# Graph layer with routed experts: expert rows accumulated into the output by indirect DMA, against plain writes to two places per node and a pair sum

## The chip, the cores and the metric

One core of one Trainium2 chip runs the whole kernel as a single program. The metric is the device time of that program in microseconds (us), lower is better. The engines are called PE (TensorE, matmuls), DVE (VectorE), ACT (ScalarE), POOL (GpSimd) and SP (SyncE, which here only issues DMAs).

## What is computed

Nodes have 256 features; there are 6,250 nodes (padded to 49 blocks of 128) and 100,000 edges, sorted by destination. Two residual layers follow each other. The first is a mean over incoming edges, the second a feed-forward layer with 8 experts of which each node uses its two best.

```python
f = layernorm(x)
agg = segment_sum(f[src], dst); deg = segment_sum(1, dst)
x1 = x + f @ W_self + (agg / max(deg, 1)) @ W_neigh + b
xn = layernorm(layernorm(x1)) * gamma + beta
top2, w = top_k(xn @ Wr + br, 2), softmax of the two
out = x1 + sum over the two experts e of w_e * (gelu(xn @ W1[e] + b1[e]) @ W2[e] + b2[e])
```

## The kernel before, in words

**Edges.** The sorted edges are cut into 196 groups of 512. For each group `gather` (L578) lets POOL issue four indirect DMAs (L584), each of 128 rows of the normalised feature table, into a ring of four groups; it waits until PE has summed the group four earlier. DVE builds one-hot masks (`one_hots`, L1118), PE multiplies masks and rows (`group`, L828), and DVE adds the sums to `agg` in SBUF (`add_sums`, L1177).

**Blocks.** When all edges of a block of 128 nodes are in (blocks go from the last node to the first), `turn_sums`, `product`, `x1_sums`, `normal`, `router`, `choose`, `place` and `slots` give x1 of the block, its normalised rows, the two experts of each node and a place in each expert's list. `store_x1` (L435) writes x1 to `out`, and `scatter_rows` (L587, L592) lets POOL write each normalised row, with its share and its node number behind it, to the two places in the DRAM table `expert_rows`. Four of the blocks (0, 3, 6, 9) and the last one are not scattered: all eight experts are run on them ("dense"), summed in SBUF (`early_sum`, `dense_sum`).

**Tiles.** Whenever enough blocks are placed, DVE hands out tiles of 128 rows of one expert (`hand_out`; 13 lists, 95 tiles). SP loads the expert's W1 and the tile (`load_w1_of`, `load_rows`), PE turns the rows and runs the two products (L904, L930), DVE adds b2 and multiplies by the share (`weighted`, L1303 and L1305), and `add_rows` (L603) lets POOL issue an indirect DMA with `compute_op=ALU.add` (L606) that adds the 128 results to the rows of `out` named by the node numbers. As a node's two results may be in flight at once, each such DMA waits until the one before has landed:

```python
hold(S.y_added, 16 * j)
hold(S.y_set, j + 1)
pool.indirect_dma_start(out, ..., y_out[...][:, :], None, compute_op=ALU.add).then_inc(S.y_added, 16)
```

**Order.** `plan` (L49) works out ahead for every step the slot in which it comes; every engine then walks the same slots `t` of 0 to END in a loop of its own (POOL's at L621, DVE's at L1352). A slot holds one edge group for t < 196, so a slot's POOL work is four gathers, then scatters, then `add_rows`. There is no barrier between slots: each engine runs through its own list and waits on semaphores alone. The list is in order, so what is behind a wait waits too. After the last group come the tiles that are left and the dense last block, whose eight experts (L954, L965, L1338, L1344, L1348) end the program with a store.

Of the kernel before, what the change touches and what calls it, by code (L numbers as in the profile page):

```python
# [6 lines left out]
P = 128  # L7
# [13 lines left out]
XF = 3  # L21
XP = 6
XR = 10
XW = 3
XY = 6
CONSTS = 18
RAW = 4
DENSE_BLOCKS = (0, 3, 6, 9)
DENSE_GAP = (1.25, 2.4)
FIRST_LIST = 8  # L30
# [18 lines left out]
def plan(NB, NG, NE):  # L49

# [62 lines left out]
    return done_at, block_at, dense_at, lists, tile_at, list_of, order  # L113


def build(nc, x, src, dst, w_self, w_neigh, b_gnn, gamma, beta, w_r, b_r, w1, b1, w2, b2, out):
# [13 lines left out]
    done_at, block_at, dense_at, lists, tile_at, list_of, order = plan(NB, NG, NE)  # L130
    NJ = len(list_of)
    EARLY = NE * len(DENSE_BLOCKS)
    UNITS = EARLY + NJ
    unit_of_tile = [order.index((True, j)) for j in range(NJ)]
    unit_of_dense = [order.index((False, u)) for u in range(EARLY)]
    rank = [n - sum(d < n for d in DENSE_BLOCKS) for n in range(NB)]
    for d, n in enumerate(DENSE_BLOCKS):
        assert dense_at["sum"][NE * d] < block_at["choose"][n + 2]
        assert d < 1 or dense_at["hidden"][NE * d - 1] <= block_at["copy_normal"][n]
        assert d < 2 or dense_at["sum"][NE * (d - 1) - 1] < block_at["x1"][n]  # L140
# [8 lines left out]
    rows_tab = nc.dram_tensor("expert_rows", [NE * CAP + P, R], F32, kind="Internal").ap()  # L149
# [6 lines left out]
    with ExitStack() as ctx:  # L156
# [37 lines left out]
        node_i = sb("node_i", [P, NB], I32)  # L194
# [6 lines left out]
        empty_row = sb("empty_row", [P, R])  # L201
# [4 lines left out]
        missed = sb("missed", [P, NT])  # L206
# [57 lines left out]
        acc = [dst_i[:, a * D:(a + 1) * D].bitcast(F32) for a in range(2)]  # L264
        dense_t = dst_i[:, 2 * D:2 * D + DK * P].bitcast(F32).rearrange("p (k t) -> p k t", k=DK)
        assert 2 * D + DK * P <= NT

# [21 lines left out]
        class Pass:  # L289
# [4 lines left out]
            def __init__(self, name, planned):  # L294
# [36 lines left out]
                self.y_added = one("y_added")  # L331
# [8 lines left out]
                self.x1_out = ring_of("x1_out", XF)  # L340
# [25 lines left out]
            sem(n) for n in ("d_hidden", "d_biased", "d_gelu", "d_result", "d_sum", "d_share", "d_out"))  # L366
        LAST = NB - 1
# [19 lines left out]
        def stores_of(slot, n):  # L387

            return len([m for m in range(n + 1) if m % XF == slot and m not in DENSE_BLOCKS])
# [8 lines left out]
        def _(sp):  # L398
# [25 lines left out]
            sp.dma_start(out[NP:NP + P, :], empty_row[:, 0:D]).then_inc(trash_out, 16)  # L424
            sp.dma_start(rows_tab[NE * CAP:NE * CAP + P, :], empty_row[:, :]).then_inc(trash_out, 16)
            sp.wait_ge(table_out, 16 * LC_N)

            def load_nodes(S, n, b):
                s = S.slot(n, XF)
                hold(S.normal, S.freed(n, XF))  # L430
                hold(S.x1_out[s], 16 * (stores_of(s, n - 1) if S.planned else n))
# [16 lines left out]
            def close_lists(S, n_lists):  # L448

                sp.wait_ge(S.listed, n_lists)  # L450
                for e0 in range(0, NE, 4):
                    ends = load_values(mybir.EngineType.SP, end_i[0:1, e0:e0 + 4], NE * CAP - P, **unchecked)
                    for end in ends:
                        sp.dma_start(rows_tab[bass.ds(end, P), :], empty_row[:, :]).then_inc(S.ends_out, 16)
                sp.wait_ge(S.ends_out, 16 * NE)

            def load_w1(e):

                w = (UNITS + e) % XW
                hold(main.hidden, min(UNITS + e - XW + 1, UNITS))  # L460
                hold(d_hidden, max(e - XW + 1, 0))
# [9 lines left out]
            def load_rows(S, j):  # L471
                s = S.slot(j, XR)
                hold(S.y_added, 16 * S.freed(j, XR))
                at, = load_values(mybir.EngineType.SP, list_i[0:1, bass.ds(j, 1), 1], NE * CAP, **unchecked)
# [11 lines left out]
            for t in range(END):  # L486
# [8 lines left out]
                for n in routed_in(t, "store"):  # L495
                    store_x1(main, n, NB - 1 - n)
# [5 lines left out]
                for u in early_in(t, "sum", -1):  # L502
                    if u % NE == NE - 1:
                        d = u // NE
                        sp.wait_ge(d_sum, 2 * (u + 1))
                        sp.dma_start(nodes(out, NB - 1 - DENSE_BLOCKS[d]), acc[d % 2]).then_inc(d_out, 16)
                for j in tiles_in(t, "hidden", 2):
                    load_w1_of(main, j)
                for j in tiles_in(t, "turn", 2):
                    c = list_of[j]  # L510
                    if c > seen:
                        all_placed(main, lists[c][0])
# [8 lines left out]
            sp.dma_start(nodes(out, 0), xf[LAST % XF][:, :]).then_inc(d_out, 16)  # L521
            sp.wait_ge(trash_out, 32)
            sp.wait_ge(d_out, 16 * (len(DENSE_BLOCKS) + 1))

            n_miss = sp.value_load(missed_i[0:1, 0:1], min_val=0, max_val=2 * NT * P)
            with sp.If(n_miss > 0):
                sp.wait_ge(edges_done, 1)
                load_nodes(again, 0, 0)
                store_x1(again, 0, 0)
                with sp.Fori(1, NB) as n:  # L530
                    load_nodes(again, n, n)
                    store_x1(again, n, n)
# [4 lines left out]
                with sp.Fori(1, NJ_ALL) as j:  # L537
                    load_rows(again, j)
                    load_w1_of(again, j)

        @block.gpsimd
        def _(pool):
# [11 lines left out]
            pool.iota(node_i[:, :], [[P, NB]], base=0, channel_multiplier=1).then_inc(consts, 1)  # L554
# [7 lines left out]
            pool.memset(empty_row[:, 0:D + 1], 0.0).then_inc(consts, 1)  # L562
            pool.iota(empty_row[:, D + 1:R].bitcast(I32), [[0, 1]], base=NP, channel_multiplier=1).then_inc(consts, 1)
# [31 lines left out]
            def x1_stored(S, n):  # L595

                if S.planned:
                    for s in range(XF):
                        pool.wait_ge(S.x1_out[s], 16 * stores_of(s, n))
                else:  # L600
                    pool.wait_ge(S.x1_out[0], 16 * (n + 1))

            def add_rows(S, j):  # L603
                hold(S.y_added, 16 * j)
                hold(S.y_set, j + 1)
                pool.indirect_dma_start(out, bass.IndirectOffsetOnAxis(row[S.slot(j, XR)][:, D + 1:R].bitcast(I32), 0),  # L606
                                        y_out[S.slot(j, XY)][:, :], None, compute_op=ALU.add).then_inc(S.y_added, 16)
# [12 lines left out]
            seen = -1  # L620
            for t in range(END):  # L621
# [4 lines left out]
                for j in tiles_in(t, "add"):  # L626
                    if list_of[j] > seen:
                        seen = list_of[j]
                        x1_stored(main, lists[seen][0])
                        pool.wait_ge(trash_out, 32)  # L630
                    add_rows(main, j)
# [3 lines left out]
            with pool.If(n_miss > 0):  # L635
                with pool.Fori(0, NT) as t:
# [9 lines left out]
                x1_stored(again, NB - 1)  # L646
                add_rows(again, 0)
                with pool.Fori(1, NJ_ALL) as j:
                    add_rows(again, j)
                pool.wait_ge(again.y_added, 16 * NJ_ALL)  # L650

        @block.scalar
        def _(act):
# [122 lines left out]

            n_miss = act.value_load(missed_i[0:1, 0:1], min_val=0, max_val=2 * NT * P)
# [22 lines left out]
        def _(pe):  # L800
# [168 lines left out]
            for t in range(END):  # L969
# [29 lines left out]
                for j in tiles_in(t, "result"):  # L999
                    results(main, j)  # L1000
# [8 lines left out]
            with pe.If(n_miss > 0):  # L1009
                with pe.Fori(0, NT) as t:  # L1010
                    pe.wait_ge(m_gathered, 16 * (t + 1))
                    pe.sem_inc(gate_pe, 1)
                    with pe.Fori(0, NB) as w:
                        pe.wait_ge(m_hot, NB * t + w + 1)
                        pe.wait_ge(m_add, NB * t + w + 1)
# [26 lines left out]
        def _(dve):  # L1042
# [85 lines left out]
            low = missed[:, :].bitcast(I32)  # L1128
            dve.tensor_scalar(low, dst_i[:, :], P - 1, None, ALU.bitwise_and)
# [355 lines left out]
```

## Time and profile before

| | us |
|---|---|
| median of 3 runs | 1395.11 |
| lowest, highest | 1390.53, 1397.42 |
| the profiled execution's own time | 1393.12 |
| its span, first to last instruction | 1391.3 |
| mean granted TensorE clock | 0.918 of full |

The profile shows one execution. "Busy" counts instructions, not waits; "idle before" names what ended an engine's idle time; "issue" there means that nothing in the profile held the engine. An indirect DMA appears twice: as the time in which POOL writes it out (its row on POOL) and as the transfer that lands later.

### The profile page before, as it was taken

Reading aid. Unit: us, or ns where it says so; the run is one execution under the profiler, and the core shown is the slowest. Engines: PE = TensorE matmul, PEld = TensorE weight load, DVE = VectorE, ACT = ScalarE, POOL = GpSimd, SP = SyncE. Lnnn points to the kernel's source line nnn. Section 1 sums busy time; section 2 is a strip of 40 time slices with the busy share of each in tenths; the row PEclk is TensorE's granted clock in tenths of the full one; section 3 lists DMA queues with packets and bytes.
Section 4 is the critical chain, followed back from the end, with each engine's and each line's share of the span. In section 5 each row is a group of like instructions: output and inputs, shape, how many; then the busy total and the mean of one; then the engine's idle time right before and its main releaser. Section 6 shows DMA issues by size and latency. Waiting matters only on the chain.

```text
span 1391.3 us, 21109 instructions
## 1 busy us (share of the span) xinstructions
PE 1105.4 (79%) x6086; PEld 967.7 (70%) x6087; DVE 801.6 (58%) x2598; ACT 424.8 (31%) x794; POOL 1027.7 (74%) x1040
## 2 busy tenths in 40 slices
PE   0379999999969777878776876887797779778888
PEld 0258888989858666767666765776676678667777
DVE  6956766686756546646555555555565455543344
ACT  5502333233224223423332332323232324112222
POOL 6577777777777777777777777777777767777741
PEclk9989999999979889989898898988989999999999
DMA  9767566576565465655656565655656666686663
GB/s 336 249 224 234 179 187 194 180 223 215 134 180 171 133 180 165 198 143 160 183 147 191 146 194 148 194 148 162 180 159 170 162 173 183 180 216 187 177 162 93
DMA packets 149747, 251.81 MB, mean 181 GB/s; under 512 B 25088, under 2 KB 86784, under 8 KB 149504
## 3 DMA queue, kind: packets, MB, share of 16 engines
q0 software_dynamic: 55536, 126.90, 34.9%
q1 hardware_dynamic: 90832, 120.25, 27.2%
q10 hardware_dynamic: 3264, 3.28, 0.7%
q8 instruction: 54, 0.88, 0.3%
q14 instruction: 61, 0.50, 0.1%
HBM read 212.09 MB, written 38.24 MB: 180 GB/s over the span
## 4 chain that ended last, share of the span: by engine, by line
POOL 43%; PE 28%; issue 19%; DVE 6%; DMA 2%; ACT 1%; DVEq 0%; SPq 0%; POOLq 0%; ACTq 0%
POOL ring L584 33%; PE bank L828 10%; PE bank L904 6%; PE bank L930 6%; POOL expert_rows L592 5%; POOL out L606 5%; PE bank L816 2%; ACT heap L689 1%; DVE agg L1177 1%; PE bank L954 1%; PE bank L965 1%; DMA heap<-in_x 1%; PE bank L857 1%; DMA out<-inside,row 1%; DVE onehot L1118 1%
## 5 line engine op out<-in xcount | busy, mean ns | idle before, releaser
L584 POOL DMA_INDIRECT ring<-feature_table,src_sb x768 | 751.0, 978 | 244.3 <-issue 231.4
L828 PE MATMUL bank<-ring,onehot 128*128 128x257 f32 x1568 | 443.9, 433 | 252.5 <-issue 176.0
L828 PEld LDWEIGHTS bank<-ring,onehot 128*128 128x128 f32 x1568 | 330.3, 216 | 327.2 <-issue 240.6
L1177 DVE SCALAR_TENSOR_TENSOR agg<-bank,in_first,agg 128x257 f32 x196 | 94.5, 482 | 263.2 <-PE bank L828 208.9
L904 PE MATMUL bank<-row_t,heap 128*128 128x128 f32 x1520 | 192.3, 281 | 0.0
L1294 DVE TENSOR_TENSOR heap<-bank,b_sb 128x512 f32<-128x512 f32 x127 | 87.6, 690 | 174.7 <-PE bank L904 131.0
L930 PE MATMUL bank<-heap 128*128 x760 | 184.6, 386 | 4.2 <-DVE y_out L1303 2.2
L904 PEld LDWEIGHTS bank<-row_t,heap 128*128 128x128 f32 x1520 | 186.7, 200 | 0.6
L744 ACT ACTIVATE row_t<-bank,gb_sb 128x128 f32<-128x128 f32 x190 | 76.7, 454 | 318.2 <-PE bank L816 316.2
L751 ACT ACTIVATE heap<-heap 128x512 f32<-128x512 f32 x127 | 80.0, 630 | 300.3 <-DVE heap L1294 300.3
L930 PEld LDWEIGHTS bank<-heap 128*128 128x128 f32 x760 | 141.1, 193 | 21.7 <-issue 4.9
L1118 DVE TENSOR_TENSOR onehot<-iota,target 128x512 f32<-128x512 f32 x196 | 134.3, 686 | 6.0 <-DVE xf L1194 4.7
L592 POOL DMA_INDIRECT expert_rows<-rows,slot_i x88 | 90.7, 1031 | 26.8 <-issue 26.8
L606 POOL DMA_INDIRECT out<-y_out,row x47 | 77.2, 1642 | 27.7 <-issue 16.6
L606 POOL DMA_INDIRECT out<-inside,row x48 | 78.1, 1627 | 26.3 <-issue 14.2
L1177 DVE SCALAR_TENSOR_TENSOR agg<-bank,in_second,agg 128x257 f32 x196 | 93.2, 475 | 0.0
L938 PE MATMUL bank<-heap 128*128 128x256 f32 x256 | 63.4, 392 | 8.2 <-DVE dst_i L1329 8.1
L904 PE MATMUL bank<-dst_i,heap 128*128 128x128 f32 x512 | 62.5, 275 | 0.0
L904 PEld LDWEIGHTS bank<-dst_i,heap 128*128 128x128 f32 x512 | 61.2, 192 | 1.6 <-issue 0.5
L706 ACT COPY sums_t<-bank 128x512 f32<-128x512 f32 x49 | 28.6, 583 | 106.3 <-PE bank L816 106.3
L711 ACT ACT_TABLE_LOAD x47 | 60.3, 1283 | 0.8
L938 PEld LDWEIGHTS bank<-heap 128*128 128x128 f32 x256 | 47.9, 194 | 15.6 <-issue 9.6
(162 smaller groups left out, 1219.8 us busy)
## 6 DMA issues: line engine op xcount, KB each, us to landing
heap<-in_w SPq DMA_DIRECT2D x270, 256.0 KB
ring<-feature_table,src_sb POOLq DMA_INDIRECT x768
row<-expert_rows SPq DMA_DIRECT2D x95, 129.0 KB, 4.0
xf<-in_x SPq DMA_DIRECT2D x49, 128.0 KB
ff<-feature_table SPq DMA_DIRECT2D x49, 128.0 KB
out<-xf SPq DMA_DIRECT2D x45, 128.0 KB, 1.8
feature_table<-heap SPq DMA_DIRECT2D x6, 896.0 KB, 5.8
heap<-in_w SPq DMA_DIRECT2D x4, 1024.0 KB, 5.8
```

Of the source, the lines that this page charges most:

```text
L584: pool.indirect_dma_start(ring[:, q * GT + i, 0:D], None, x if t < RAW else table, bass.IndirectOffsetOnAxis(src_sb[:, k:k + 1], 0)).then_ ...
L592: pool.indirect_dma_start(rows_tab, bass.IndirectOffsetOnAxis(slot_i[s][:, c:c + 1], 0), rows[s][:, c, :], None).then_inc(S.scattered[s], 16)
L606: pool.indirect_dma_start(out, bass.IndirectOffsetOnAxis(row[S.slot(j, XR)][:, D + 1:R].bitcast(I32), 0), y_out[S.slot(j, XY)][:, :], None ...
L744: last = act.activation(row_t[s][:, k, :], turned_b[:, k * P:(k + 1) * P], ACT.Identity, bias=gb_sb[:, 1, k:k + 1], scale=gb_sb[:, 0, k:k ...
L751: act.activation(hid[s], hid[s], ACT.Gelu).then_inc(S.gelu, 1)
L828: last = pe.matmul(bank[t % 2][:, 0:D + 1], onehot[:, q, i, :], ring[:, q * GT + i, :], start=(i == 0), stop=(i == GT - 1))
L904: last = pe.matmul(hidden_b[:, c * P:(c + 1) * P], w1_of[w][:, k, c * P:(c + 1) * P], turned[:, k, :], start=(k == 0), stop=(k == DK - 1))
L930: last = pe.matmul(result_b[:, 0:D], hid[s][:, k, :], w2_sb[:, k, bass.ds(e, 1), :].rearrange("p o d -> p (o d)"), start=(k == 0), stop=(k ...
L938: last = pe.matmul(result_b[:, 0:D], hid[unit_of_dense[u] % 2][:, k, :], w2_sb[:, k, u % NE, :], start=(k == 0), stop=(k == HK - 1))
L1118: dve.tensor_tensor(onehot[:, q, :, :], iota[:, :].unsqueeze(1).broadcast_to([P, GT, P]), target[:, g * GT:(g + 1) * GT].unsqueeze(2).broa ...
L1177: last = dve.scalar_tensor_tensor(out=a, in0=bank[t % 2][:, 0:D + 1], scalar=mask[:, g:g + 1], in1=a, op0=ALU.mult, op1=ALU.add)
L1294: dve.tensor_tensor(hid[S.slot(u, 2)], hidden_b[:, :].rearrange("p (k t) -> p k t", k=HK), b1_sb[:, bass.ds(e, 1), :].rearrange("p o k -> ...
```

## The change

Each node gets two neighbouring rows in a new DRAM table `node_rows`, one per chosen expert. POOL writes a tile's results there by an indirect DMA without accumulation (`put_rows`). As no two tiles write the same row, a put waits only for the put two before it. x1 of a block is no longer stored: it stays in the block's place in `agg`, whose sums have been used by then. Later each block that is not dense is merged: SP loads its 128 x 512 pairs (256 KB), the two halves are added, x1 is added, and SP stores 128 x 256 (128 KB) to `out`.

Of 44 merges, 16 lie in the stage of edge groups (slots 158 to 194, two apart), with both additions on DVE and the load two slots ahead; they use two buffers. The other 28 come at the end: additions of pairs on POOL behind its last put, additions of x1 on DVE, three behind each dense expert's sum, with five buffers, three of them in the gather ring. Loads of blocks in list 12 wait until all puts have landed. `merge_claim` compares counts and sends the kernel into its general second pass if a block merged in the stage could lack a tile.

Beside that: the row ring has 9 places for 10; the W1 of the last five dense experts are issued by ACT; 16 tiles of empty rows, for 1, are written in slots 10 to 25; the bitwise AND on `dst_i` stands one operation later in the start, and `claims` (DVE, slot 3) loses two 128 x 784 operations. With these inputs the second pass is not entered.

```diff
-XR = 10
+XR = 9
+EMPTY = 16
+MERGE_CLAIMS = ((32, 12), (40, 16), (46, 24))
+MERGE_BUFFERS = 5
...
+    merges = []
+    at = 0
+    for n, upto in (*MERGE_CLAIMS, (NB - 2, NB - 2)):
+        c = [n for n, _ in lists].index(n)
+        at = max(at, tile_at["add"][lists[c][1] - 1] + 4)
+        for m in range(len(merges) and merges[-1][0] + 1, upto + 1):
+            if m not in DENSE_BLOCKS:
+                merges.append((m, c, at if c < len(lists) - 1 and at < NG else None))
+                at += 2
...
+        def x1_of(S, n):
+            return agg[:, NB - 1 - n, 0:D] if S.planned else ...
...
-            def store_x1(S, n, b):
-                s = S.slot(n, XF)
-                hold(S.x1_set, n + 1)
-                sp.dma_start(nodes(out, b), xf[s][:, :]).then_inc(S.x1_out[s], 16)
+            def load_pair(i):
+                n, c, at = merges[i]
+                k = merge_buffer[i]
+                if k >= 2:
+                    sp.wait_ge(summed, NG)
+                out_sem, base = merge_out[k]
+                sp.wait_ge(out_sem, base + 16 * merge_use[i])
+                tiles_put(hold, main, lists[c][1])
+                b = NB - 1 - n
+                in_sem, _ = merge_in[k]
+                sp.dma_start(merge_b[k], node_rows[2 * P * b:2 * P * (b + 1), :].rearrange("(p c) d -> p (c d)", c=2)).then_inc(in_sem, 16)
+            def store_merged(i):
+                k = merge_buffer[i]
+                sp.wait_ge(merged, i + 1)
+                out_sem, _ = merge_out[k]
+                sp.dma_start(nodes(out, NB - 1 - merges[i][0]), merge_b[k][:, 0:D]).then_inc(out_sem, 16)
...
-                for n in routed_in(t, "store"):
-                    store_x1(main, n, NB - 1 - n)
+                for i in merges_in(t, -1):
+                    store_merged(i)
+                for i in merges_in(t, 2):
+                    load_pair(i)
...
-            for e in range(NE):
+            for e in range(XW):
                 load_w1(e)
+            for i in range(STAGE_MERGES, len(merges) + 3):
+                if i < len(merges):
+                    load_pair(i)
+                if i >= STAGE_MERGES + 3:
+                    store_merged(i - 3)
...
-            def add_rows(S, j):
-                hold(S.y_added, 16 * j)
+            def put_rows(S, j):
+                if S.planned:
+                    tiles_put(hold, S, max(j - 1, 0))
...
                 hold(S.y_set, j + 1)
-                pool.indirect_dma_start(out, ..., compute_op=ALU.add).then_inc(S.y_added, 16)
+                pool.indirect_dma_start(node_rows, ..., y_out[S.slot(j, XY)][:, :], None).then_inc(S.y_put[S.slot(j, 2)], 16)
+            def add_pair(i):
+                k = merge_buffer[i]
+                in_sem, base = merge_in[k]
+                pool.wait_ge(in_sem, base + 16 * (merge_use[i] + 1))
+                pool.tensor_tensor(merge_b[k][:, 0:D], merge_b[k][:, 0:D], merge_b[k][:, D:2 * D], ALU.add).then_inc(halved, 1)
...
-            pool.wait_ge(main.y_added, 16 * NJ)
+            for i in range(STAGE_MERGES, len(merges)):
+                add_pair(i)
...
             def dense_gelu(e):
...
+                if e + XW < NE:
+                    w = (UNITS + e) % XW
+                    act.wait_ge(d_hidden, e + 1)
+                    for k in range(DK):
+                        act.dma_start(w1_of[w][:, k, :], w1[e + XW, k * P:(k + 1) * P, :]).then_inc(main.w1_in[w], 16)
...
+            def add_x1(i):
+                m = merge_b[merge_buffer[i]][:, 0:D]
+                dve.wait_ge(halved, i + 1)
+                dve.tensor_tensor(m, m, x1_of(main, merges[i][0]), ALU.add).then_inc(merged, 1)
...
                 for e in dense_in(t - 1):
                     dense_sum(e)
+                    for i in merges_beside(e):
+                        add_x1(i)
...
+                for i in merges_in(t):
+                    add_pair(i)
+                    add_x1(i)
+            for i in range(min(STAGE_MERGES + 3 * NE, len(merges)), len(merges)):
+                add_x1(i)
```

## Rows read from the trace of the kernel before

**Rows 1.** Page, the chain that ended last: share of the span by engine.
```profile
POOL 43%; PE 28%; issue 19%; DVE 6%; DMA 2%; ACT 1%; DVEq 0%; SPq 0%; POOLq 0%; ACTq 0%
```

**Rows 2.** Page, costliest groups: busy us, mean ns of one | idle before, releaser.
```profile
L584 POOL DMA_INDIRECT ring<-feature_table,src_sb x768 | 751.0, 978 | 244.3 <-issue 231.4
...
L592 POOL DMA_INDIRECT expert_rows<-rows,slot_i x88 | 90.7, 1031 | 26.8 <-issue 26.8
L606 POOL DMA_INDIRECT out<-y_out,row x47 | 77.2, 1642 | 27.7 <-issue 16.6
L606 POOL DMA_INDIRECT out<-inside,row x48 | 78.1, 1627 | 26.3 <-issue 14.2
```

**Rows 3.** Waits of POOL over the whole span: us in total, times, longest us.
```profile
POOL out L606 <- issue: 30.8, 87, 3.5
...
POOL ring L584 <- PE bank L828: 12.0, 6, 10.5
```

**Rows 4.** Timeline of POOL: first gather of slot 4, last gather, first and last add behind it.
```profile
55.39 0.95 POOL L584 DMA_INDIRECT ring<-feature_table,src_sb  x1 [10.47 <-PE bank L828]
...
1332.81 0.95 POOL L584 DMA_INDIRECT ring<-feature_table,src_sb  x1 [0.30 <-issue]
1334.07 1.61 POOL L606 DMA_INDIRECT out<-y_out,row  x1 [0.30 <-issue]
...
1365.39 1.55 POOL L606 DMA_INDIRECT out<-y_out,row  x1 [3.56 <-DMA out<-y_out,row]
```

**Rows 5.** Stretches: us; busy us (count) of PE, PEld, DVE, ACT, POOL; clock, DMA, GB/s.
```profile
0.00:35.00 35.00, 0.99 (x2) 0.51 (x3) 22.87 (x112) 18.99 (x41) 21.73 (x65) 1.00 1.01 336
355.00:1100.00 745.00, 584.42 (x3099) 507.85 (x3097) 418.27 (x1408) 233.45 (x430) 576.87 (x549) 0.88 0.59 165
1250.00:1334.00 84.00, 68.56 (x392) 59.35 (x393) 32.57 (x69) 16.28 (x35) 65.78 (x60) 0.96 0.70 191
1334.00:1391.00 57.00, 49.00 (x320) 44.40 (x319) 25.54 (x62) 15.16 (x25) 12.53 (x8) 1.00 0.45 108
```

**Rows 6.** Timeline of PE: the same step in two late slots, no wait between.
```profile
1317.60 0.38 PE L816 MATMUL bank<-ident,row 128*128 128x128 f32 x2
...
1323.53 0.38 PE L816 MATMUL bank<-ident,row 128*128 128x128 f32 x2
```

**Rows 7.** Timeline: a one-hot of DVE, and the gather that POOL issues beside it.
```profile
70.12 0.68 DVE L1118 TENSOR_TENSOR onehot<-iota,target 128x512 f32<-128x512 f32 x1
...
70.61 1.02 POOL L584 DMA_INDIRECT ring<-feature_table,src_sb  x1 [0.30 <-issue]
```

**Rows 8.** Timeline of DVE in the tail: last tile's result, first and second dense sum.
```profile
1358.08 0.35 DVE L1305 TENSOR_SCALAR y_out<-y_out,row 128x256 f32<-128x256 f32 x1
...
1364.70 0.48 DVE L1348 SCALAR_TENSOR_TENSOR xf<-bank,spread,xf 128x256 f32<-128x256 f32 x1 [0.65 <-PE bank L965]
...
1368.22 0.49 DVE L1348 SCALAR_TENSOR_TENSOR xf<-bank,spread,xf 128x256 f32<-128x256 f32 x1 [0.65 <-PE bank L965]
```

**Rows 9.** DMA issues: line engine op xcount, KB each, median us to landing.
```profile
row<-expert_rows SPq DMA_DIRECT2D x95, 129.0 KB, 4.0
...
out<-xf SPq DMA_DIRECT2D x45, 128.0 KB, 1.8
...
expert_rows<-rows,slot_i POOLq DMA_INDIRECT x88, 3.0
...
out<-dst_i SPq DMA_DIRECT2D x4, 128.0 KB, 3.1
...
ws_sb<-in_w_self SPq DMA_DIRECT2D x1, 256.0 KB, 4.4
```

**Rows 10.** An addition of two 128x256 operands on DVE: ns min/median/max, first, last start.
```profile
L1194 DVE TENSOR_TENSOR xf<-xf,bg_sb x49: 424/425/478, 77.6 to 1350.2; 128x256 f32<-128x256 f32 x49
```

**Rows 11.** Groups of POOL by shape: one 128x128 operand read: busy us, mean ns.
```profile
L570 POOL TENSOR_SCALAR_AFFINE_SELECT upper<-ones 128x128 f32<-128x128 f32 x1 | 0.3, 285 | 0.0
```

**Rows 12.** Waits of SP's queue: us in total, times, longest us.
```profile
SPq L438 <- DVE xf L1207: 531.9, 42, 21.8
```

More of the change, by code:

```diff
@@ L22 @@
 XP = 6
-XR = 10
+XR = 9
 XW = 3
 XY = 6
-CONSTS = 18
+CONSTS = 20
+EMPTY = 16
 RAW = 4
@@ L129, in build @@
     assert first_of[-1] == NB and NG % GS == 0 and NJ_ALL <= P and DK == 2 and NE == 8
-    done_at, block_at, dense_at, lists, tile_at, list_of, order = plan(NB, NG, NE)
+    done_at, block_at, dense_at, lists, tile_at, list_of, order, merges = plan(NB, NG, NE)
     NJ = len(list_of)
@@ L133, in build @@
     UNITS = EARLY + NJ
+    merge_buffer = [i % 2 if at is not None else i % MERGE_BUFFERS for i, (n, c, at) in enumerate(merges)]
+    merge_use = [merge_buffer[:i].count(merge_buffer[i]) for i in range(len(merges))]
+    STAGE_MERGES = len([at for n, c, at in merges if at is not None])
     unit_of_tile = [order.index((True, j)) for j in range(NJ)]
@@ L385, in early_in, with merges_in, merges_beside, tiles_put @@
             return [u for u in range(EARLY) if dense_at[step][u] - ahead == t]
-        def stores_of(slot, n):
-            return len([m for m in range(n + 1) if m % XF == slot and m not in DENSE_BLOCKS])
+        def merges_in(t, ahead=0):
+            return [i for i in range(STAGE_MERGES) if merges[i][2] - ahead == t]
+        def merges_beside(e):
+            return range(STAGE_MERGES + 3 * e, min(STAGE_MERGES + 3 * (e + 1), len(merges)))
+        def tiles_put(hold, S, count):
+            if S.planned:
+                for k in range(2):
+                    hold(S.y_put[k], 16 * ((count + 1 - k) // 2))
+            else:
+                hold(S.y_put[0], 16 * count)
+        def x1_of(S, n):
+            return agg[:, NB - 1 - n, 0:D] if S.planned else agg[:, bass.ds(n, 1), 0:D].rearrange("p o d -> p (o d)")
         def dense_in(t):
@@ L539, in _, with merge_again @@
                     load_w1_of(again, j)
+                def merge_again(n):
+                    in_sem, _ = merge_in[0]
+                    out_sem, base = merge_out[0]
+                    sp.dma_start(merge_b[0], node_rows[bass.ds(n * (2 * P), 2 * P), :].rearrange("(p c) d -> p (c d)", c=2)).then_inc(in_sem, 16)
+                    hold(merged, n + (len(merges) + 1))
+                    sp.dma_start(nodes(out, n), merge_b[0][:, 0:D]).then_inc(out_sem, 16)
+                    hold(out_sem, n * 16 + (base + 16 * (merge_buffer.count(0) + 1)))
+                sp.wait_ge(again.y_put[0], 16 * NJ_ALL)
+                merge_again(0)
+                with sp.Fori(1, NB) as n:
+                    merge_again(n)
         @block.gpsimd
@@ L1262, in hand_out @@
                 counts = small_b[0:1, D + 32:D + 32 + NE]
+                if S.planned and lists[c][0] in [m for n, m in MERGE_CLAIMS]:
+                    dve.tensor_copy(snap[:, [m for n, m in MERGE_CLAIMS].index(lists[c][0]), :], counts)
                 if whole:
@@ L1446, in _, with merge_again @@
                     tile_again(j)
+                def merge_again(n):
+                    in_sem, base = merge_in[0]
+                    m = merge_b[0]
+                    hold(in_sem, n * 16 + (base + 16 * (merge_buffer.count(0) + 1)))
+                    dve.tensor_tensor(m[:, 0:D], m[:, 0:D], m[:, D:2 * D], ALU.add).then_inc(halved, 1)
+                    hold(halved, n + (len(merges) + 1))
+                    dve.tensor_tensor(m[:, 0:D], m[:, 0:D], x1_of(again, n), ALU.add).then_inc(merged, 1)
+                merge_again(0)
+                with dve.Fori(1, NB) as n:
+                    merge_again(n)
 def kernel(x, src, dst, L0_gnn_W_self, L0_gnn_W_neigh, L0_gnn_b, L0_ffn_gamma, L0_ffn_beta, L0_ffn_Wr, L0_ffn_br,
```

157 lines of the change are left out of this document (88 added, 69 removed).

## The prediction

> **What bounds the kernel now.** I read four things in this order. First the chain that ended last: POOL holds 43% of it and PE 28% [rows 1]; so POOL is the suspect, but a share of a chain is no proof. Second the costliest groups [rows 2]: what POOL does is write out indirect DMAs. A gather costs 978 ns, a scatter into the expert rows 1031 ns, an accumulating add 1.63 us (1627 and 1642 ns), and each is followed by about 0.30 us of "issue", which nothing holds (244.3 us over 768 gathers, 26.8 us over 88 scatters). Third, POOL's waits [rows 3]: for PE it waits 12.0 us in the whole program, 10.5 of it once, ahead of the gather at 55.39 [rows 4]. Fourth I add up: 768 gathers x 1.28 = 982 us, 88 scatters x 1.335 = 117 us, 87 adds x (1.635 + 0.354) = 173 us, together 1272 us. From the gather at 55.39 to the end of the last one at 1333.76 are 1278 us [rows 4]. POOL does nothing else there and waits for nobody: it is the bound of the whole stage, and a microsecond off its list is one off the stage, until PE comes last.
>
> How near is PE? From 355 to 1100 it is busy 584 of 745 us, from 1250 to 1334 68.6 of 84 us [rows 5]. Two late slots without a wait lie 5.93 us apart on PE [rows 6], where POOL's list (four gathers and an add) takes 5.11 + 1.94 = 7.05 us.
>
> The tail starts at 1334 and is another regime. The remaining 8 adds run one behind the other until 1366.9 [rows 4], but the program ends with the dense block, whose sums follow each other every 3.52 us from 1364.70 on [rows 8], a PE and DVE chain of eight. The span ends at 1391.3; the execution took 1393.1 us, 2 us below the median of 1395.1 and inside the spread of the runs. I work against the profiled 1393.1 and add the 2 us at the end.
>
> **The stage.** An add becomes a put: an indirect write of 128 rows without accumulation. No row shows it with this table, but a scatter is the same kind of instruction with nearly the same bytes (1031 ns), and a gather takes 978. I take 1.03 us, from the nearest row; the ends are 0.98 and the 1.63 of now, should the price hang on something else than the accumulation. With 1.03 each of 87 puts saves 0.60 us: **-52 us**. The 0.354 us of issue ahead of an add against 0.305 ahead of a scatter, 87 times [rows 2, 3], is what waiting for the landing of the add before adds there: **-4 us**. The start loses two DVE operations in slot 3 and has one wait of 10.5 us of POOL on PE [rows 3]; the other waits of that kind sum to 1.5 us, so I take **-1 us**, between 0 and 2.
>
> PE gives a part back. A late slot's POOL list falls to 5.11 + 1.34 = 6.45 us, still above PE's 5.93, but slots vary, with blocks and lists in some and none in others. I take **+3 us**, ends 0 and 27 (half of the gain, a rival below).
>
> On DVE the 16 stage merges add 32 additions of 0.425 us [rows 10], two every second slot, on an engine busy 418 of 745 us and 33 of 84 us [rows 5]. That is hidden, if DVE doesn't wait there: the load is issued two slots ahead, some 13 us, and a comparable load lands in 4.4 us [rows 9]. SP's load waits for puts that POOL's list has two slots earlier; behind it are the W1 and row loads for the slot two on, which have those two slots as cover. If it were gone, the late time would come to PE slot by slot (a rival). SP on the other hand loses the x1 stores, on which it waited 531.9 us [rows 12] off the path. Its ring of rows is one place shorter, so a row load waits for the put of the tile 8 earlier, one slot back in the dense late list: cover of about two slots again, 0. The 16 writes of empty rows and the claims' few small DVE operations are small beside this: 0.
>
> Do the additions of DVE hold up POOL? The gather beside a one-hot addition took 1.02 us instead of 0.95 [rows 4, 7]. All gathers together are 768 x (0.978 - 0.95) = 21 us longer than the short one; if the 196 one-hots made all of it, that is 0.11 us each. For 32 additions: **+2 us**, end +14 if each held POOL for its whole 0.425 us. The Trainium skill, SBUF — State Buffer, "Who interferes with whom", says that a DVE instruction with two SBUF inputs and a GpSimd instruction that reads SBUF exclude each other for the whole instruction; by that rule the cost would be at its upper end, and the small stretch in the row speaks against it for indirect DMAs. Stage: -52 - 4 - 1 + 3 + 2 = **-52 us**.
>
> **The tail.** On the old time axis: the last tile's results are ready at 1358.43 [rows 8], the last put lands some 3 to 4 us later (a scatter takes 3.0 to land [rows 9]). Of the 28 end merges the first five loads can go out before; but DVE adds x1 of the first three only behind the first dense sum, at 1365.2 [rows 8]. The first store goes out near 1366, and the load that needs its buffer near 1368. From there 22 more loads follow, and five buffers go round. One round of a buffer: load of 256 KB 4.4 us (nearest row; a 129 KB load under the stage's traffic takes 4.0), addition on POOL 0.7, addition on DVE 0.42 with its place behind the dense sums, some 0.6, two issues of SP and its fixed order 0.5, store 128 KB 2.0 (1.8 and 3.1 in [rows 9]): 8.2 us, 1.64 us per block. For POOL's addition of two 256-wide operands the nearest row is an operation on one 128-wide operand, 0.285 us [rows 11]; twice to four times that is 0.57 to 1.14, I take 0.7. So the last load goes out at 1368 + 22 x 1.64 = 1404, and its round of 8.2 ends at 1412, against 1391.3: **+21 us**. DVE has 3 additions per dense sum to do, 1.3 us beside 1.64 of its own in 3.52: not the bound.
>
> Ends of that term: if merges kept up with the eight sums, only four and a store would remain, +5. Bytes set a floor above it: behind 1365 go 23 loads, 28 stores and W1 of five experts, 12.3 MB; at the 336 GB/s of the start, where the DMA engines are full [rows 5], 37 us, so 1402, +11. With a load of 6, a POOL addition of 1.14 and a store of 3.1 the round is 11 us, 2.2 per block, +36.
> The Trainium skill, DMA: Bandwidth & Descriptors, "Anatomy of one DMA", fits a transfer by 2.0 us plus bytes over 436 GB/s; by an estimate from that a load takes 2.6 and a store 2.3 us, a round 6.6, and the tail would be at +13. The 4.4 us of the row stands against it.
>
> Sum: 1393.1 - 52 + 21 = 1362; with 2 us to the median **1364 us**.
>
> **Rivals.**
> *The tail runs at the pace of the DMA engines* (a mechanism of size, not of sign): the round is shorter than the row says, the floor of +11 decides: 1354. For it: DMA share only 0.45 in the tail [rows 5]; against: the 4.4 us.
> *PE becomes the bound in the stage* before POOL has given its 0.6 us per tile: late, 5.93 against 6.45 leaves little, and from 1250 on PE is busy 82%. With half the gain kept, 1364 + 26 = 1390. Against: from 355 to 1100 PE idles 160 us where 34 are wanted.
> *Slower, the end merges crawl*: place, the 28 merges behind the last put; price, 27 blocks' worth of pace behind 1368; they eat the stage's 52 us from about 2.8 us per block on (a round of 14 us). At 3.5 us, the end is 1368 + 27 x 3.5 = 1462, +71: 1414. For it: the trace has loads which go round a busy system slowly (share 1.01 in the first 35 us [rows 5]); against: no row of 256 KB near that.
> *The put costs what the add cost* (the change doesn't do what it says): nothing gained on POOL but 4 us, 1395 - 4 + 21 + 2 = 1414. The scatter's 1031 ns speaks against it.
> *Stage merges stall something*: each of 16 holds SP or DVE, or holds POOL for whole additions; 1 to 2 us each, 16 to 32 us: 1380 to 1396.
>
> **How the numbers follow.** Chances: the forecast 0.62, DMA pace 0.14, PE 0.09, crawl 0.06, put dear 0.04, stalls 0.05. A measurement of this kernel can tell about 0.5%, 7 us, from no change: faster means below 1388, slower above 1402. Faster: 0.61 + 0.14 + 0.04 of the PE case + 0.03 of the stalls = 0.82. Same: 0.01 + 0.05 + 0.02 = 0.08. Slower: 0.10, crawl and dear put. For the range I take stage -60 with tail +11 below (1346, and 3 for the tail faster still: 1343) and tail +36 with stage -44 above (1387): 1343 to 1387. It leaves out the slower cases and half of the PE case.
>
> **What would show it.** In the profile after: put rows of about 1.03 us; POOL without waits from 55 on, its last gather some 50 us earlier, near 1282; late slots of about 6.4 us; gathers still near 0.98; nothing behind SP's pair loads; in the tail POOL additions near 0.7 us, loads about 1.6 us apart, the end some 78 us behind the last gather, where it is 57 now. I am wrong if puts stay at 1.6, if PE's list sets late slots, if that tail is over 95 us or under 65.

## The result, and the profile after

The changed kernel takes **1378.67 us** (median of 10 runs, 1371.63 to 1382.14) beside 1394.55 us for the kernel before in 10 runs of the same sitting: ratio 0.9882, 95% interval 0.9863 to 0.9902. The forecast was 1364, so the sign is right and the gain is half of the one forecast: 16 us in place of 31. The profiled execution took 1374.87 us, 4 us below its median, with a span of 1373.1 against 1391.3.

First POOL, whose list was said to be the stage. Page of the kernel after, costliest groups (columns as [rows 2]):

```profile
L663 POOL DMA_INDIRECT ring<-feature_table,src_sb x768 | 750.8, 978 | 245.7 <-issue 228.6
...
L682 POOL DMA_INDIRECT node_rows<-inside,row x48 | 48.8, 1016 | 24.7 <-issue 13.4
L682 POOL DMA_INDIRECT node_rows<-y_out,row x47 | 48.9, 1040 | 23.7 <-issue 13.4
```

A put takes 1016 and 1040 ns, where an accumulating add took 1627 and 1642 [rows 2]; a gather takes 978 ns as before. The timeline of POOL gives the first and the last gather of the stage, the first put behind it, and POOL's last addition:

```profile
54.41 0.95 POOL L663 DMA_INDIRECT ring<-feature_table,src_sb  x1 [9.45 <-PE bank L914]
...
1276.44 0.95 POOL L663 DMA_INDIRECT ring<-feature_table,src_sb  x1 [0.32 <-issue]
1277.69 1.01 POOL L682 DMA_INDIRECT node_rows<-y_out,row  x1 [0.30 <-issue]
...
1362.82 0.72 POOL L689 TENSOR_TENSOR ring<-ring 128x256 f32<-128x256 f32 x1 [1.46 <-DMA ring<-node_rows]
```

From the gather at 54.41 to the end of the last one at 1277.39 are 1223.0 us; before they were 1278.4 [rows 4]. **The stage gained 55.4 us, and the start 1.** Behind the last gather the program ran 57.5 us before (1391.3 - 1333.76) and runs 95.7 now (1373.1 - 1277.39): **the tail lost 38.2 us.** -56.4 + 38.2 = -18.2, the difference of the spans. So the question is the tail: 17 us more than the +21 forecast.

The stretches after (columns as [rows 5]; the third is the tail, the fourth the part of it in which the end merges run):

```profile
299.00:1044.00 745.00, 616.90 (x3376) 540.91 (x3374) 450.82 (x1506) 246.09 (x454) 568.01 (x574) 0.91 0.55 171
1194.00:1277.00 83.00, 77.22 (x471) 68.22 (x470) 42.37 (x92) 20.11 (x42) 63.32 (x65) 1.00 0.74 236
1278.00:1373.00 95.00, 52.40 (x309) 45.48 (x307) 38.56 (x90) 14.81 (x24) 27.90 (x36) 0.86 0.62 190
...
1315.00:1345.00 30.00, 18.94 (x108) 16.56 (x107) 13.18 (x28) 2.52 (x4) 10.35 (x14) 0.94 0.76 232
```

Late in the stage PE is now busy 77.2 of 83 us, so it stands close behind POOL. From 1315 to 1345 nothing is full: PE 63%, DVE 44%, POOL 35%, the DMA engines 76%. That is a chain of waits, and the chain in order of time shows it (start, us, what):

```profile
1311.10 3.50 DMA out<-pair
...
1314.61 0.33 SPq L485
...
1314.98 3.85 DMA out<-ring
...
1318.89 0.33 SPq L485
...
1319.27 2.89 DMA out<-dst_i
...
1322.17 0.33 SPq L485
...
1322.55 4.62 DMA out<-ring
...
1337.89 3.49 DMA ring<-node_rows
```

Here the chain goes store, load issued by SP (L485), store, load. From 1337.89 on it also goes, three times, through the landing of a load and the addition behind it. What SP itself waited for between 1311 and 1360 tells which wait is the usual one (us in total, times, longest; L444 and L485 are waits ahead of a load, L491 ahead of a store):

```profile
SPq L491 <- DVE ring L1386: 14.6, 4, 13.2
SPq L444 <- DMA out<-ring: 14.0, 12, 2.2
SPq L485 <- DMA out<-pair: 8.7, 5, 3.1
SPq L485 <- DMA out<-dst_i: 2.7, 3, 1.1
```

Loads waited 20 times for a store to land, 25.4 us in all. For additions SP waited 13.2 us once, ahead of the first store, and some 3 us after that. The reason lies in SP's order. SP issues load i and, right behind it, store i-3. Load i needs the buffer of block i-5, whose store SP issued right behind load i-2. So two loads on, a load waits for the store that left 0.4 us behind load i-2, and the pace is (0.4 + landing of a store) / 2. How long stores and loads take to land, from the views of their two lines (all 44 of each; the end's loads alone have a median of 3.5 us):

```profile
DMA to landing us min/median/max: 1.9/3.5/5.0
...
DMA to landing us min/median/max: 2.8/3.9/5.9
```

Stores (first row) take 3.5 us in the median: (0.4 + 3.5) / 2 = 1.95 us a block. Measured: from the load at 1314.61 to the 22nd after it at 1358.88, 2.01 us each. The end itself is POOL's closing drain, an instruction with which each engine ends its list (L174; duration in ns, then the start):

```profile
L174 POOLq DRAIN  x1: 8740/8740/8740, 1364.1 to 1364.1; - x1
...
L174 SPq DRAIN  x1: 53/53/53, 1368.1 to 1368.1; - x1
```

SP has seen the last store land at 1368.1; POOL, whose last addition ended at 1363.54, drains until 1372.8, and only then the span ends. Before, the same drain stood beside the dense block, whose store SP saw land only at 1391.0:

```profile
L156 POOLq DRAIN  x1: 8022/8022/8022, 1371.7 to 1371.7; - x1
```

One more row of the page, as a warning: the chain that ended last, by engine.

```profile
PE 67%; issue 12%; DVE 11%; DMA 4%; POOL 3%; ACT 1%; DVEq 1%; SPq 0%; POOLq 0%; ACTq 0%
```

POOL had 43% of it [rows 1] and has 3%. Yet POOL still waits for nearly nothing in the stage: its list of 768 gathers (996.5 us with the idle time before them, 9.5 of it ahead of the first), 88 scatters (117.0) and 87 puts (118.9) sums to 1223 us behind that first wait. Where two engines are nearly level, the chain goes by one or the other.

### The profile page after: what moved, and what is told of

The parts are those of the page before. It is cut to its first block, busy times and chain, and to the rows that moved or that the text cites. A ratio compares the mean times of both kernels' runs of the same rounds, so it can differ in the third digit from the quotient of the medians.

```text
span 1373.1 us, 21333 instructions
## 1 busy us (share of the span) xinstructions
PE 1096.9 (80%) x6086; PEld 962.3 (70%) x6087; DVE 824.3 (60%) x2667; ACT 424.5 (31%) x794; POOL 990.6 (72%) x1070
## 4 chain that ended last, share of the span: by engine, by line
PE 67%; issue 12%; DVE 11%; DMA 4%; POOL 3%; ACT 1%; DVEq 1%; SPq 0%; POOLq 0%; ACTq 0%
PE bank L914 25%; PE bank L990 14%; PE bank L1016 11%; PE bank L1024 4%; PE bank L902 4%; PE bank L943 3%; PE bank L945 3%; POOL ring L663 2%; DVE agg L1261 2%; DMA out<-ring 2%; DVE onehot L1207 2%; ACT heap L769 1%; DMA heap<-in_x 1%; DVE heap L1394 1%; DMA ring<-node_rows 1%
## 5 line engine op out<-in xcount | busy, mean ns | idle before, releaser
L914 PE MATMUL bank<-ring,onehot 128*128 128x257 f32 x1568 | 431.5, 424 | 211.1 <-issue 150.7
L914 PEld LDWEIGHTS bank<-ring,onehot 128*128 128x128 f32 x1568 | 323.6, 212 | 282.0 <-issue 212.9
L682 POOL DMA_INDIRECT node_rows<-inside,row x48 | 48.8, 1016 | 24.7 <-issue 13.4
L682 POOL DMA_INDIRECT node_rows<-y_out,row x47 | 48.9, 1040 | 23.7 <-issue 13.4
L791 ACT ACT_TABLE_LOAD x47 | 60.3, 1283 | 0.8
```

The lines of the kernel that those rows point to most:

```text
L682: pool.indirect_dma_start(node_rows, bass.IndirectOffsetOnAxis(row[S.slot(j, XR)][:, D + 1:R].bitcast(I32), 0), y_out[S.slot(j, XY)][:, :] ...
L914: last = pe.matmul(bank[t % 2][:, 0:D + 1], onehot[:, q, i, :], ring[:, q * GT + i, :], start=(i == 0), stop=(i == GT - 1))
```

## The experiments

Theory: the stage is settled by the price of a put; the tail is set by the end merges' round of buffers, and POOL's drain closes it. Rivals: other parts of the change cost time in the stage; the DMA engines set the pace of the merges; the order of SP does.

**plain_before: the add loses only its accumulation.** In the kernel before; rows overwrite each other, so the sum of a node's two results is left out.

```diff
-                                        y_out[S.slot(j, XY)][:, :], None, compute_op=ALU.add).then_inc(S.y_added, 16)
+                                        y_out[S.slot(j, XY)][:, :], None).then_inc(S.y_added, 16)
```

> The kernel before, with its 95 writes of expert rows made plain and everything else kept, the wait for the write before too. It leaves out the accumulation: a node's row in the output is overwritten by its expert results. If the price of the indirect write hangs on the accumulation, an add row falls from 1.63 to about 1.0 us, the last gather comes 52 to 57 us earlier, and as the tail is the old one, the time is about 1394 - 55 = 1339 us. If the price does not hang on it, the time stays at 1394. If PE takes over the stage, something like 1365.

Measured: 1339.09 us, ratio 0.9602 (0.9586 to 0.9618). Groups of POOL, then (second fence) its timeline:

```profile
L606 POOL DMA_INDIRECT out<-inside,row x48 | 48.2, 1005 | 24.9 <-issue 13.8 <-DMA out<-inside,row 6.1 <-DMA out<-y_out,row 5.0
L606 POOL DMA_INDIRECT out<-y_out,row x47 | 48.2, 1025 | 27.7 <-issue 18.5 <-DMA out<-y_out,row 5.2 <-DVE y_out L1305 2.3
```

```profile
1279.41 0.95 POOL L584 DMA_INDIRECT ring<-feature_table,src_sb  x1 [0.30 <-issue]
```

1627 ns become 1005 by that alone, and the last gather goes out at 1279.4, 3 us from the changed kernel's. So the 0.6 us were the price of accumulating. The changed kernel and the seven variants below that keep its 16 stage merges start their last gather between 1272.4 and 1281.1, so 3 us are within their spread. The 16 stage merges, the empty rows and the claims cost at most a few us: plain_before still waits for the landing of the write before (35.3 us of idle time before its 87 writes of the stage, 29.0 in the changed kernel), and some 4 us of other cost could hide behind that.

**no_end: the changed kernel without the 28 end merges.** The output of their blocks is left out.

```diff
+    merges = [m for m in merges if m[2] is not None]
...
```

> The changed kernel without its 28 merges at the end; it leaves out the output of those 28 blocks (SP only waits until all puts have landed). If the end merges are the whole reason why 56 us won in the stage became 16, the tail behind the last gather falls from 96 to 57 to 60 us, and the time from 1379 to about 1341. If something else in the tail grew too (SP, W1 from ACT), it stays above 1350.

Measured: 1341.15 us, ratio 0.9601 (0.9576 to 0.9626), span 1340.8, last gather:

```profile
1279.60 0.95 POOL L665 DMA_INDIRECT ring<-feature_table,src_sb  x1 [0.30 <-issue]
```

The tail is 60.3 us long, 2.8 more than before. The rest of the 38.2, 35.4 us, is the end merges, with the drain of POOL that they push to the end.

**dve_pairs: the end blocks' pair additions on DVE.** POOL has then nothing behind its last put.

```diff
-            for i in range(STAGE_MERGES, len(merges)):
-                add_pair(i)
...
                     for i in merges_beside(e):
+                        add_pair(i)
                         add_x1(i)
```

> The changed kernel with the 28 end additions of pairs on DVE in place of POOL, ahead of each addition of x1. Theory: POOL's closing drain of 8.7 us, which starts only after its last addition, and POOL's additions beside DVE's small operations cost 5 to 7 us on the path: 1379 - 6 = 1373, POOL's drain starts near 1306 and the span ends some 3.5 us behind the last store's issue. Rival: the buffers' round alone sets the end, then 1377 to 1379. Rival: DVE, with twice the additions, becomes the bound and it is slower than 1380.

Measured: 1371.42 us, ratio 0.9825 (0.9806 to 0.9845). The drain now starts at 1306.0 and is hidden:

```profile
L174 POOLq DRAIN  x1: 8720/8720/8720, 1306.0 to 1306.0; - x1
...
L174 SPq DRAIN  x1: 53/53/53, 1369.2 to 1369.2; - x1
```

The pace stays at 2.03 us (22 loads from 1315.36 to 1360.12), so the additions' engine is not what sets it; from the last load to the end it takes 9.4 us in place of 14.2, and that is the drain. By the medians 7 us were gained, by the two profiled executions 3.6, as the last load goes out 1.2 us later here; the drain's 5 us are the part that the traces show.

**buffers8: eight buffers in place of five, stores six loads behind.**

```diff
-MERGE_BUFFERS = 5
+MERGE_BUFFERS = 8
...
-            for i in range(STAGE_MERGES, len(merges) + 3):
+            for i in range(STAGE_MERGES, len(merges) + 6):
...
-                if i >= STAGE_MERGES + 3:
-                    store_merged(i - 3)
+                if i >= STAGE_MERGES + 6:
+                    store_merged(i - 6)
```

> The changed kernel with 8 end buffers for 5 and stores 6 loads behind for 3. Theory: the tail is a round of five buffers at 10 us, so with 8 the pace falls from 2.0 us per block towards the floor that the bytes set, 1.2 to 1.5 us, and the time falls by 10 to 16 us to about 1366. Rival: the DMA engines are at what they can do with this mix of loads and stores, then the pace stays at 2.0, each load and store takes longer to land, and the time stays at 1378.

Measured: 1373.34 us, ratio 0.9848 (0.9831 to 0.9864): a miss, and the one that turned the theory. With more than half as many buffers again, the pace is 2.03 us (19 loads from 1317.66 to 1356.23). SP's waits from 1300 to 1375:

```profile
SPq L446 <- DMA out<-ring: 16.6, 14, 3.1
```

A round of buffers doesn't set the pace. The 5 us gained fit the three loads fewer that have to wait for a buffer, 2.0 us each. But eight buffers with stores six behind leave the same **two** loads between a store and the load that needs its buffer as five with three. The pace should be (0.4 + landing) / (buffers - lag). The next two runs change each of these numbers alone.

**b5_lag4: five buffers, stores four behind.** One load of room instead of two.

```diff
...
-                if i >= STAGE_MERGES + 3:
-                    store_merged(i - 3)
+                if i >= STAGE_MERGES + 4:
+                    store_merged(i - 4)
```

> Five buffers, stores 4 loads behind in place of 3: one number changed. By the theory of the order the load now waits for the store issued just before it: pace 3.9 us per block in place of 2.0, 22 x 1.9 = +42 us, about 1420. By the theory of a round of five buffers (load, additions, store in turn, 10 us per round) or of the DMA engines nothing changes: 1379, at most a few us more.

Measured: 1402.04 us, ratio 1.0075 (1.0043 to 1.0108), slower than the kernel before. Timeline of SP:

```profile
1342.45 0.33 SPq L485 DMA_DIRECT2D dst_i<-node_rows  x1
1342.82 0.43 SPq L491 DMA_DIRECT2D out<-pair  x1
1345.92 0.33 SPq L485 DMA_DIRECT2D pair<-node_rows  x1
```

Each load goes out as the store before it lands; from 1311.17 to 1385.53 they are 3.38 us apart. The loss is 23 us and not the 42 of the order theory, as with less under way a store lands sooner (median 2.8 us, below): (0.4 + 2.8) / 1 = 3.2.

**b8_lag4: eight buffers, stores four behind.** Room of four. The edit is shown against buffers8.

```diff
...
-                if i >= STAGE_MERGES + 6:
-                    store_merged(i - 6)
+                if i >= STAGE_MERGES + 4:
+                    store_merged(i - 4)
```

> Eight end buffers as before, but stores 4 loads behind. New theory: in SP's fixed order a load waits for the landing of a store that was issued only (buffers - lag) loads earlier, 2 with 5 buffers and lag 3, and 2 with 8 and 6. A store lands in 3.5 us and is issued 0.4 us behind a load, so the pace is 3.9/2 = 2.0 us per block in both. With 8 and 4 it is four loads, the wait is gone, and what is left is the way from load to store (5 us over 4 loads) and the bytes: 1.3 to 1.5 us per block, 22 loads x 0.5 to 0.7 = 11 to 15 us below the changed kernel, 1364 to 1368. Rival: the DMA engines can do no more, 2.0 us stays, 1373.

Measured: 1360.15 us, ratio 0.9762 (0.9733 to 0.9792); the pace is 1.37 us (22 loads from 1315.12 to 1345.24). By the formula it would be (0.4 + 4.3) / 4 = 1.2, so something else has taken over. The stretch from 1315 to 1345, and (second fence) the stores' landing:

```profile
1315.00:1345.00 30.00, 22.50 (x140) 19.78 (x139) 18.79 (x41) 3.79 (x6) 14.15 (x19) 1.00 0.99 333
```

```profile
DMA to landing us min/median/max: 1.7/4.3/6.1
```

The DMA engines are busy 0.99 and move 333 GB/s, what they moved when full at the start [rows 5], so the bytes may set the pace here. SP's waits from 1315 to 1346 name something else beside that (L493 is ahead of a store, L446 ahead of a load):

```profile
SPq L493 <- DVE ring L1388: 7.3, 13, 1.4
SPq L446 <- DMA out<-ring: 2.1, 2, 1.3
```

The wait for a buffer is nearly gone, as the order theory has it. Now stores wait for additions, which stand behind loads that take 4.4 us to land (3.5 in the changed kernel) and, on DVE, behind the dense sums. Whether that path or the bytes would give way last was not tried. POOL's drain again closes the program, from 1350.5 for 8.74 us.

**b8_act: as b8_lag4, the stores issued by ACT.** Why does a store land in 3.5 us, when rows of before had 1.8 [rows 9]? Either because it stands behind a load in SP's queue or because the DMA engines are shared. The edit is shown against b8_lag4.

```diff
-                if i >= STAGE_MERGES + 4:
-                    store_merged(i - 4)
...
                 for e in dense_in(t):
+                    for i in merges_beside(e - 2) if e >= 2 else ():
+                        store_merged(i)
                     dense_gelu(e)
```

> Eight buffers, and the stores of the end blocks issued by ACT, three at a time between two dense experts, so that SP's queue holds nothing but loads; everything is still computed. Theory queue (a store behind a load in one queue lands only just behind that load, which is why it takes 3.5 us in the changed kernel): a store that is the first of its three has no load ahead of it in ACT's queue and lands in about 2.0 us, while loads are in flight beside it; the median store about 2.3. Theory engines (the DMA engines are shared by what is in flight, whatever the queue): stores still land in 3.5 us or more whenever loads are under way, 4.3 when the DMA engines are full. The loads' pace follows from ACT's bursts, about 1.4 us a block, and the time from it, about 1360 us, by either; the landing of the stores decides.

Measured: 1358.8 us, ratio 0.9749 (0.9705 to 0.9792). The stretch, and the stores' landing on ACT's queue:

```profile
1315.00:1345.00 30.00, 20.59 (x128) 17.74 (x127) 18.64 (x40) 3.15 (x5) 12.74 (x18) 0.93 0.97 315
```

```profile
DMA to landing us min/median/max: 1.7/4.1/7.3
```

ACT's queue holds W1 loads too, the last of them at 1324. The 13 stores that ACT issues from 1330 to 1345 have no load ahead of them any more, and take as long:

```profile
DMA to landing us min/median/max: 3.3/4.1/6.7
```

The theory of the queue falls, at least while the DMA engines are full. In the changed kernel the first store of the tail speaks against it as well: the last load ahead of it on SP's queue left 13 us earlier, and it takes 3.50 us (1311.10 in the chain above). Beside it the same two rows of b5_lag4 and of buffers8:

```profile
1315.00:1345.00 30.00, 15.17 (x72) 13.12 (x72) 8.26 (x18) 1.89 (x3) 6.01 (x9) 0.83 0.53 152
```

```profile
DMA to landing us min/median/max: 2.2/2.8/3.8
```

```profile
1315.00:1345.00 30.00, 23.30 (x132) 20.62 (x131) 15.33 (x35) 3.79 (x6) 9.55 (x13) 0.88 0.82 237
```

```profile
DMA to landing us min/median/max: 1.7/3.4/5.3
```

Five kernels, by DMA share from 1315 to 1345: 0.53, 0.76, 0.82, 0.97, 0.99; a store's landing: 2.8, 3.5, 3.4, 4.1, 4.3 us (all stores of merges; those of buffers8's end alone take 3.6). In the tail it goes with how much is under way. That this is the cause was not tried by itself, and the share can't be the whole of it: the 1.8 us of [rows 9] come from the edge stage, where the share was 0.59 and more [rows 5], above that of b5_lag4.

**dve_b8_lag4: both edits**, the additions of dve_pairs and the buffers of b8_lag4 together.

> Both: pairs added on DVE, 8 buffers, stores 4 behind. If the two gains are apart (POOL's drain and the order on SP), 1379 - 7 - 13 = 1359. If DVE with 6 additions per dense sum becomes the bound (6 x 0.42 + 1.64 = 4.2 us per three blocks, 1.4 per block) it stays near 1360 to 1362.

Measured: 1354.99 us, ratio 0.9716 (0.9671 to 0.976). The two gains in time add up within the interval. The pace does not gain: 1.53 us a block (22 loads from 1311.02 to 1344.71), with DVE busy 24.5 us from 1315 to 1345.

**best: as dve_b8_lag4, with 24 blocks merged in the stage and 20 at the end.**

```diff
-MERGE_CLAIMS = ((32, 12), (40, 16), (46, 24))
+MERGE_CLAIMS = ((28, 8), (32, 20), (42, 24), (46, 28))
```

> The same with more merges in the stage: lists 28, 32, 42, 46 stand for blocks up to 8, 20, 24, 28; 24 merges in the stage and 20 at the end. A stage merge costs POOL nothing, so the stage keeps its length, and 8 merges less at 1.4 us are 11 us less of tail: 1348. If stage merges cost something after all, it is above 1355.

Measured: **1345.66 us** (1341.78 to 1348.62), ratio 0.9658 (0.9623 to 0.9694), span 1344.5. The last gather starts at 1274.87, within the spread of the kernels with 16 merges in the stage, so the eight more cost the stage nothing that shows; the drain is out of the way:

```profile
L174 POOLq DRAIN  x1: 8720/8720/8720, 1303.9 to 1303.9; - x1
```

It beats both kernels. It is 6.6 us above plain_before, which has no merges at all.

## Why the prediction was right in the stage and wrong in the tail

**The stage, -52 forecast, -55.4 measured (and -1 for the start).** The groups within the stage, from the first gather's start to the last one's end, add up. 87 puts are busy 89.9 us where the adds were 142.7: -52.8, forecast -52. The idle time before them fell from 33.3 to 29.0: -4.3, forecast -4. (Groups of POOL by line in that stretch of after, then of before:)

```profile
L682 POOL DMA_INDIRECT node_rows<-inside,row x45 | 45.9, 1019 | 16.2 <-issue 13.1 <-DMA node_rows<-y_out,row 2.8 <-DMA node_rows<-inside,row 0.3
L682 POOL DMA_INDIRECT node_rows<-y_out,row x42 | 44.0, 1047 | 12.8 <-issue 12.8
```

```profile
L606 POOL DMA_INDIRECT out<-inside,row x45 | 73.4, 1632 | 17.0 <-issue 14.2 <-DMA out<-y_out,row 2.9
L606 POOL DMA_INDIRECT out<-y_out,row x42 | 69.3, 1650 | 16.3 <-issue 16.3
```

The gathers' idle time without the first wait rose from 233.8 to 236.3, and their busy time fell by 0.2: +2.2, forecast +3 for PE. The scatters gave 0.5. The first gather comes 1.0 earlier, forecast 1. Forecast was also +2 for DVE's additions; the gathers' mean of 978 ns has not moved, so it is 0, as far as a mean can tell that lies between 974 and 982 ns in the other variants (3 us either way). plain_before shows that the put's price alone does nearly all of this.

**The tail, +21 forecast, +38.2 measured: the step that failed.** The prediction let a tail over 95 us prove it wrong; it is 95.7. The time lies in the stated range all the same, and that is partly luck: +38.2 is above the +36 of the range's upper end, and a stage 12 us better than the -44 taken beside it made up for that. The tail's three pieces, behind the end of the last gather:

- The first load that waits for a buffer: forecast 34.2 us behind (1368 on the old axis), measured 37.2 (1314.61). The first store goes out at 1311.10, 1.5 us later than forecast, and lands in 3.5 us, not 2.0.
- 22 blocks: forecast 1.64 us each, measured 2.01: +8.2. This is the mis-sized term, and not its size alone. It was worked out as a round, 8.2 us over five buffers; the chain in time and buffers8 show that a buffer's round is not what sets it. "Two issues of SP and its fixed order" stood in it as 0.5 us, while that order is the mechanism: a load waits for a store that left two loads earlier. And "store 128 KB 2.0" was too short by 1.5 us. The 1.8 us of [rows 9] came from stores of another stage; why the tail's take longer stays open in part, as said with b8_act. Of the other terms, a load lands in 3.5 us at the end (4.4 taken), an addition on POOL takes 0.73 (0.7). The prediction's other price was an estimate of 2.3 us for a store by the fit of the Trainium skill, DMA: Bandwidth & Descriptors, "Anatomy of one DMA", made for GpSimd's path, while these stores go by SP's. It is below the medians of the tail here, 2.8 to 4.3 us; the rows decide. The round of 6.6 us worked out from it adds up to 6.7, which changes nothing.
- From the last load to the end: forecast 8.2, measured 14.2, of which POOL's drain, named nowhere in the prediction, is about 5, as dve_pairs shows.

3.0 + 8.2 + 6.0 = 17.2 us, the whole miss.

**The rivals.** The put costs what the add cost: refuted, 1.03 us against 1.63. Stage merges stall something: refuted at the 16 to 32 us of that rival by plain_before, whose stage is as long within a few us. PE becomes the bound in the stage: not here; the late slots are POOL's, puts lie 6.33 and 6.51 us apart (1226.34, 1232.67, 1239.18; forecast 6.4), but PE at 77.2 of 83 us leaves little more to take. The pace of the DMA engines: not in the changed kernel (share 0.76), but they are full in b8_lag4, at 1360, where they may be the next floor. The end merges crawl: the right place, at 2.0 us and not 3.5; b5_lag4 reaches 3.38 and is then slower than before, as that rival said for 2.8 and more.

**DVE beside POOL.** For gathers beside DVE's additions the prediction took +14 us as the upper end; the gathers' mean says 0. Beside POOL's own additions it is otherwise. DVE in the tail of the kernel after, where POOL adds from 1304.69 to 1307.46:

```profile
1305.51 0.65 DVE L1316 TENSOR_TENSOR choice<-iota,top_f 128x16 f32<-128x16 f32 x1
1306.20 0.64 DVE L1318 TENSOR_TENSOR both<-choice 128x8 f32<-128x8 f32 x1
```

and the same operations in dve_pairs, where POOL adds nothing:

```profile
1305.83 0.17 DVE L1313 TENSOR_TENSOR choice<-iota,top_f 128x16 f32<-128x16 f32 x1
1306.04 0.17 DVE L1315 TENSOR_TENSOR both<-choice 128x8 f32<-128x8 f32 x1
```

0.17 us become 0.65. The Trainium skill, SBUF — State Buffer, "Who interferes with whom", says that a DVE instruction with two SBUF inputs contends with a GpSimd instruction that reads SBUF; the trace agrees for POOL's additions. The same section reports that `tensor_tensor` was not seen to stall a DMA, which the prediction left out when it put the rule's cost at the upper end; the gathers' 978 ns agree with that. From the last tile's result to the first dense sum it takes 7.72 us (1302.54 to 1310.26) against 6.62 before [rows 8] and 6.60 in dve_pairs (1303.70 to 1310.30), so 1.1 us of the late first store came from POOL's additions.

## What to carry to other kernels

Where one queue issues loads and stores in a fixed order, count the loads between a store and the load that reuses its buffer: the pace is the store's landing over that number, until another wait takes over as in b8_lag4, and buffers that only lengthen the lag buy no pace. Take a landing time from a stretch like the one it is for: here a store took 1.8 us in the edge stage, and 2.8 to 4.3 us in the tails as the DMA engines filled from 0.53 to 0.99. Before work moves to an engine at the end of a program, see what that engine still does after its last instruction.

## What had not been expected of the hardware

- POOL's closing drain takes 8.0 to 8.7 us in these kernels (8022, 8740, 8720 ns). It cost nothing in dve_pairs, where it starts at 1306.0, and 5 us in the changed kernel, where SP was done at 1368.1.
- Accumulating into memory costs POOL 0.6 us per 128 rows in writing the DMA out: 1627 ns with it, 1005 without, with nothing else changed.
- TensorE's granted clock was 1.00 (2.4 GHz) in the tail of before [rows 5]. In that of after it was 1.00 up to 1315 (PE busy 30.0 of 37 us) and 0.50 (1.2 GHz) from 1355 on, behind PE's last work, which ended before 1350; the 0.86 of the row is the mean. From 1315 to 1345 it was 0.83 in b5_lag4 (PE busy 15.2 of 30 us), 0.94 in the changed kernel (18.9), 1.00 in b8_lag4 (22.5), but 0.88 in buffers8 (23.3): PE's busy share alone doesn't order them, and what does was not tried.
